# Attention inside a transformer layer: the next head's keys loaded two iterations ahead in four pieces, and a head's values described as 2 KB rows

## The chip, the cores and the metric

The kernel runs on one core of a Trainium2 chip. The metric is the device time in microseconds (us) of one execution; lower is better.

## What the reference computes

The input x has 2 batches of 2048 rows of 512 numbers in fp32. After a layer norm, differential attention with 16 heads of width 32 and a mixture-of-experts block with a shared expert are computed from the normalized rows, and both are added to x. Only the attention is touched here:

```python
attn1 = softmax(q1 @ k1.T / sqrt(32))        # per batch and head, 2048 x 2048
attn2 = softmax(q2 @ k2.T / sqrt(32))
out   = (attn1 - lam[head] * attn2) @ v      # v: 2048 x 32
out   = heads_joined(out) @ o_w.T
```

## The kernel before, in words

The program has five stages, one after the other: `project` (norm, routing, q, k and v, written to the DRAM tensors `qd`, `kd` and `vd`), `attend`, `shared`, `experts` and `finish`. The change is in `attend`.

`attend` runs over 32 heads (2 batches of 16). A head has 4 iterations (`BPB`) of 512 query rows, and an iteration has 4 tiles (`TPB`) of 128 rows. That makes 16 tiles for each head and 512 in all. For each tile, which is called a step here and counted 0 to 15 within a head:

- TensorE makes the scores of both attentions in four halves (`half`, L623), each 1024 columns, into PSUM. VectorE copies each half out with its sign turned and finds the minimum (`lift`, L744). ScalarE takes the exponentials with their sums (`exp`, L710).
- GpSimd scales the second attention by -lambda/sum (L811, L812) and adds it to the first: three quarters of the columns by an accumulating DMA from SBUF to SBUF (L815), the last quarter by itself (L817).
- Three steps later (`TURN`) TensorE transposes the joined tile in four groups (`turn`, L642). The group with n = 1 is the first that waits for the accumulating DMA (`summed[t]`, L639). ScalarE and VectorE copy the groups to SBUF (L701, L754).
- Five and six steps later (`MEET`, `MET`), for each pair of tiles, TensorE multiplies by the values (`meet`, L653); its first group also waits for `v_in`, the landing of the head's values (L651). Then come the copy L728, `fold_o` (L664), the scaling L768 and the store to `od` (L594).

TensorE does these in a fixed order within a step: half 0, turn 0, half 1, turn 1, half 2, (meet), turn 2, (fold), half 3, turn 3. ScalarE's order is the exponentials of the tile before, read 1, the first exponentials of this tile, reads 2 and 3.

All loads are issued by SyncE (SP) in the order of `loads(g, c)`: for each tile t it waits until the scores of that tile in the iteration before are done, and then issues the four query loads of this iteration's tile (L579). The keys of a head are one buffer of two (`k`, second dimension, head % 2) and come in four loads of 512 KB (L574), which are issued ahead of the queries in `loads(g, 0)` at t = 0, after the scores of step 12 of the head before; TensorE waits for all four (`k_in`) ahead of the head's first tile. The values have one buffer. Their load (L584) is issued in `loads(g, 1)` at t = 3, after SP has waited for `av_done`, the last product of the head before, which falls in step 4. The next `meet`, in step 5, needs them. SP's loads share one DMA queue (q1 in the profile), GpSimd's accumulating DMAs use another (q0).

Of the kernel before, what the change touches and what calls it, by code (L numbers as in the profile page):

```python
# [7 lines left out]
F32 = mybir.dt.float32  # L8
# [8 lines left out]
H, DH = 16, 32  # L17
# [4 lines left out]
BPB = S // BLK  # L22
TPB = BLK // P
HEADS = B * H
# [43 lines left out]
def stand(eng, passed):  # L68


    eng.sem_inc(passed, 1)
# [425 lines left out]
def tile_of(i, t, back):  # L497

    d, place = divmod(t - back, TPB)
    if isinstance(i, int) and not 0 <= i + d < ITERS:  # L500
        return None
    return i + d, place


def attend(nc, qd, kd, vd, lam, od):
# [4 lines left out]
    with ExitStack() as ctx:  # L510
# [3 lines left out]
        k = sb("k", [P, 2, 2, S], F32R)  # L514
        v = sb("v", [P, S // P, DH])
        p = [[sb(f"p{m + 1}_{t}", [P, S]) for m in range(2)] for t in range(TPB)]
# [18 lines left out]
        lam_in, consts, iotas, k_in, v_in = map(sem, ("lam_in", "consts", "iotas", "k_in", "v_in"))  # L535
# [25 lines left out]

        @block.sync
        def _(sp):
            def loads(g, c, new_head=None, v_head=None):

                i = g * BPB + c
                for t in range(TPB):
                    if not isinstance(i, int) or i:
                        sp.wait_ge(scores, i * 16 - 16 + 4 * t + 4)
                    if t == 0 and new_head is not None:  # L570
                        for part in range(2):
                            for dup in range(2):
                                r = part * 64 + dup * DH
                                sp.dma_start(k[r:r + DH, bass.ds(new_head % 2, 1), :, :].bitcast(F32).rearrange("p o m t -> p (o m) t"),  # L574
                                             kd[part, bass.ds(new_head * DH, DH), :, :]).then_inc(k_in, 16)
                    for dup in range(2):
                        for part in range(2):
                            r = dup * 64 + part * DH
                            sp.dma_start(q[t][r:r + DH, :, :].bitcast(F32),  # L579
                                         qd[part, bass.ds(g * DH, DH), :, bass.ds(c * BLK + t * P, P)]).then_inc(q_in[t], 16)  # L580
                    if t == 3 and v_head is not None:
                        if not isinstance(v_head, int) or v_head:
                            sp.wait_ge(av_done, v_head * (S // P // 2))
                        sp.dma_start(v[:, :, :], vd[bass.ds(v_head, 1), :, :, :].rearrange("o p t d -> (o p) t d")).then_inc(v_in, 16)  # L584
                    if t % 2:
                        done = tile_of(i, t, TPB + LEAVE)
                        if done:
                            results(done[0], done[1] // 2)

            def results(i, j):  # L590
                sp.wait_ge(o_ready, i * 2 + j + 1)
                stand(sp, passed)
                dst = od[bass.ds(i // (H * BPB), 1), bass.ds(i % BPB, 1), 2 * j:2 * j + 2, :, bass.ds((i // BPB) % H, 1), :]
                sp.dma_start(dst.rearrange("b c t p h d -> (b c h p) t d"), o_out[j][:, :, :])\  # L594
                  .then_inc(o_slot[j], 16)

            sp.dma_start(lamb[:, :], lam.broadcast_to([P, H])).then_inc(lam_in, 16)
            loads(0, 0, new_head=0, v_head=0)
            for c in range(1, BPB):
                loads(0, c)  # L600
            with sp.Fori(1, HEADS) as g:
                loads(g, 0, new_head=g)
                loads(g, 1, v_head=g)
                with sp.Fori(2, BPB) as c:
                    loads(g, c)
            for n in range(PAIRS - 5, PAIRS):
                results(n // 2, n % 2)
            for j in range(2):
                sp.wait_ge(o_slot[j], ITERS * 16 + 16)
# [796 lines left out]
```

## Time and profile before

| what | value |
|---|---|
| time, median of 3 runs | 5021.3 us (5014.39 to 5032.56) |
| the profiled execution's own time | 5021.96 us |
| its span, first to last instruction | 5020.3 us |
| mean granted TensorE clock | 0.957 |
| TensorE (PE) busy | 4440.9 us, 88% |
| VectorE (DVE) busy | 3460.5 us, 69% |
| ScalarE (ACT) busy | 3292.6 us, 66% |
| GpSimd (POOL) busy | 2618.2 us, 52% |
| q0 (accumulating DMAs and GpSimd's others), share of the 16 DMA engines over the span | 41.9% |

The shares are means over five stages. The profile divides the span into instructions by engine and source line, names what ended each wait, and gives the time from the issue of a DMA to its landing. A DMA share of 1 means that all 16 DMA engines moved packets all the time.

### The profile page before, as it was taken

The page shows a single profiled execution, that of the slowest core. Times are in us where ns is not written, and L with a number is a line of the kernel's source. Part 1 is how long each engine was busy: PE and PEld are TensorE (multiplying, and loading weights), DVE is VectorE, ACT ScalarE, POOL GpSimd, SP SyncE. Part 2 cuts the span into 40 slices and gives each one's busy share as a digit, 9 for nine tenths or more (in the row PEclk, how much of TensorE's full clock was granted, in tenths as well). Part 3 has the DMA queues.
Part 4 walks back from the last instruction along what each step waited for, and adds up shares of the span by engine and source line. Part 5 has one row for each costly group of instructions (what it writes and reads, how often), then busy time and mean ns, then how long its engine had stood idle before and what let it go on. Part 6 is the DMA issues. An engine that isn't in the chain of part 4 may idle for free. (4 is left out here: it accounts for less than half of the span.)

```text
span 5020.3 us, 109641 instructions
## 1 busy us (share of the span) xinstructions
PE 4440.9 (88%) x31568; PEld 3292.6 (66%) x31568; DVE 3460.5 (69%) x7046; ACT 3292.6 (66%) x4730; POOL 2618.2 (52%) x3291
## 2 busy tenths in 40 slices
PE   8999788888888888888888888888887999999998
PEld 6888555555555555555555555555556999998776
DVE  4443689998899989998999889998996222321115
ACT  3333688898888888898989888888985211211111
POOL 3222477777777767776777777776773000000110
PEclk9999899999999999999999999999999999998999
DMA  8665688888788888888888878888886010003977
GB/s 279 204 202 197 148 170 167 170 168 178 162 170 167 173 168 168 170 171 174 165 170 170 178 162 170 167 175 167 168 170 152 28 38 36 30 34 132 283 221 277
DMA packets 492334, 815.48 MB, mean 162 GB/s; under 512 B 131315, under 2 KB 339187, under 8 KB 486144
## 3 DMA queue, kind: packets, MB, share of 16 engines
q0 software_dynamic: 89984, 423.99, 41.9%
q1 hardware_dynamic: 381184, 365.72, 25.9%
q10 hardware_dynamic: 21120, 25.17, 1.5%
q8 instruction: 27, 0.44, 0.0%
q14 instruction: 19, 0.16, 0.0%
HBM read 281.50 MB, written 160.71 MB: 88 GB/s over the span
## 5 line engine op out<-in xcount | busy, mean ns | idle before, releaser
L710 ACT ACTIVATE attend_p<-attend_p,attend_nmax 128x2048 f32<-128x2048 f32 x1024 | 2064.5, 2016 | 114.9 <-DVE attend_p L744 114.0
L642 PE MATMUL attend_p_t<-attend_ident,attend_p 128*128 128x128 f32 x8192 | 1314.3, 284 | 476.2 <-ACT attend_aT L701 239.7
L642 PEld LDWEIGHTS attend_p_t<-attend_ident,attend_p 128*128 128x128 f32 x8192 | 960.3, 143 | 1059.6 <-issue 482.1
L623 PE MATMUL attend_p_s<-attend_k,attend_q 128*128 (+1 forms) x4096 | 1491.5, 446 | 25.2 <-DMA attend_q<-qd 21.7
L744 DVE TENSOR_SCALAR_CACHE_REDUCE attend_p<-attend_p_s 128x1024 f32<-128x1024 f32 x1024 | 1244.6, 1215 | 263.5 <-PE attend_p_s L623 263.4
L744 DVE TENSOR_SCALAR_CACHE_REDUCE attend_p<-attend_p_s,attend_low 128x1024 f32<-128x1024 f32 x1024 | 1310.4, 1280 | 106.0 <-PE attend_p_s L623 72.7
L701 ACT ACTIVATE attend_aT<-attend_p_t 128x512 f32<-128x512 f32 x1536 | 866.4, 599 | 288.5 <-PE attend_p_t L642 288.5
L811 POOL TENSOR_SCALAR attend_p<-attend_p,attend_coef 128x1536 f32<-128x1536 f32 x512 | 794.5, 1552 | 107.7 <-POOL attend_coef L808 107.7
L817 POOL TENSOR_TENSOR attend_p<-attend_p 128x512 f32<-128x512 f32 x512 | 807.5, 1577 | 0.0
L623 PEld LDWEIGHTS attend_p_s<-attend_k,attend_q 128*128 128x128 f32 x4096 | 635.8, 195 | 69.6 <-issue 27.4
L653 PE MATMUL attend_p_o<-attend_aT,attend_v 128*32 128x256 f32 x8192 | 574.9, 400 | 1.0 <-ACT attend_o_sb L728 1.0
L815 POOL DMA_DIRECT2D attend_p<-attend_p x512 | 441.7, 863 | 10.1 <-POOL attend_p L812 5.1
L653 PEld LDWEIGHTS attend_p_o<-attend_aT,attend_v 128*32 128x32 f32 x8192 | 219.4, 112 | 290.0 <-issue 163.8
L1073 POOL MEMSET experts_ident<- 128x128 f32 x1 | 0.2, 209 | 766.4 <-POOLq L830 766.4
L805 POOL TENSOR_TENSOR attend_coef<-attend_sums,attend_lamb 128x1 f32<-128x1 f32 x512 | 100.0, 195 | 560.0 <-ACT attend_p L710 559.7
L754 DVE COPY attend_aT<-attend_p_t 128x512 f32<-128x512 f32 x512 | 351.3, 686 | 2.6 <-PE attend_p_t L642 2.6
L812 POOL TENSOR_SCALAR attend_p<-attend_p,attend_coef 128x512 f32<-128x512 f32 x512 | 351.4, 686 | 0.0
L989 DVE SCALAR_TENSOR_TENSOR shared_gg<-shared_th,shared_p_g 128x256 f32<-128x256 f32 x176 | 74.1, 421 | 389.3 <-ACT shared_th L953 389.3
L953 ACT ACTIVATE shared_th<-shared_p_g 128x256 f32<-128x256 f32 x176 | 67.6, 384 | 335.1 <-PE shared_p_g L65 335.1
L214 POOL DMA_INDIRECT xe<-project_xn,project_idx x128 | 124.9, 975 | 310.3 <-DVE project_idx L441 273.7
L334 ACT ACTIVATE project_both<-project_p_proj 128x512 fp32r<-128x512 f32 x128 | 76.4, 598 | 276.7 <-PE project_p_proj L65 273.9
L63 PE MATMUL shared_p_g<-shared_sxT,shared_wg_hi 128*128 128x256 f32 x704 | 198.9, 283 | 18.7 <-DMA shared_sxT<-xnt_d 11.6
(167 smaller groups left out, 6335.6 us busy)
## 6 DMA issues: line engine op xcount, KB each, us to landing
attend_p<-attend_p POOLq DMA_DIRECT2D x512, 768.0 KB, 6.0
attend_k<-kd SPq DMA_DIRECT2D x128, 512.0 KB, 8.2
attend_q<-qd SPq DMA_DIRECT2D x2048, 32.0 KB, 2.5
qd<-project_both SPq DMA_DIRECT2D x64, 512.0 KB, 2.9
kd<-project_both SPq DMA_DIRECT2D x64, 512.0 KB, 2.8
experts_ewg<-in_wge SPq DMA_DIRECT2D x32, 704.0 KB, 6.0
experts_ewu<-in_wue SPq DMA_DIRECT2D x32, 704.0 KB, 7.6
shared_sxT<-xnt_d SPq DMA_DIRECT2D x16, 1024.0 KB, 4.8
```

Source lines behind the costliest of these rows:

```text
L63: pe.matmul(out, a[0], b[0], start=first, stop=False)
L623: last = pe.matmul(p_s[n % 2][:, c * 512:(c + 1) * 512], q[t][:, n // 2, :], k[:, bass.ds((i // BPB) % 2, 1), n // 2, at:at + 512].rearran ...
L642: last = pe.transpose(p_t[n % 2][:, c, :], p[t][0][:, at:at + P], ident[:, :])
L653: last = pe.matmul(p_o[c * DH:(c + 1) * DH, :], v[:, 4 * n + c, :], aT[j][:, 4 * n + c, :], start=(n == 0), stop=(n == 3), tile_position=( ...
L701: act.activation(aT[t // 2][:, 4 * n:4 * n + 4, (t % 2) * P:(t % 2 + 1) * P], p_t[n % 2][:, :, :], ACT.Copy)\
L710: act.activation(p[t][m][:, :], p[t][m][:, :], ACT.Exp, bias=nmax[:, t, m:m + 1], scale=-1.0, accum_out=sums[:, t, m:m + 1]).then_inc(expd, 1)
L744: dve.tensor_scalar(p[t][m][:, at:at + HALF], p_s[n % 2][:, :], -1.0, low[:, t, m:m + 1] if n % 2 else HUGE, ALU.mult, ALU.min, accum_out= ...
L754: dve.tensor_copy(aT[ot // 2][:, 0:4, (ot % 2) * P:(ot % 2 + 1) * P], p_t[0][:, :, :]).then_inc(read_dve, 1)
L811: pool.tensor_scalar(p[t][1][:, SENT:S], p[t][1][:, SENT:S], coef[:, t:t + 1], 1.0, ALU.mult, ALU.mult).then_inc(scaled, 1)
L812: pool.tensor_scalar(p[t][1][:, 0:SENT], p[t][1][:, 0:SENT], coef[:, t:t + 1], 1.0, ALU.mult, ALU.mult).then_inc(scaled, 1)
L815: pool.dma_start(p[t][0][:, SENT:S], p[t][1][:, SENT:S], accum_op=ALU.add).then_inc(summed[t], 16)
L817: pool.tensor_tensor(p[t][0][:, 0:SENT], p[t][0][:, 0:SENT], p[t][1][:, 0:SENT], ALU.add).then_inc(joined, 1)
```

## The change

The four key loads of a head move into a function `load_k(head, part, dup)` with the same addresses. Those of head g + 1 are no longer issued at the start of `loads(g + 1, 0)`, but one by one in `loads(g, 1)`, each behind the four query loads of a tile t, so that SP issues them in steps 1, 2, 3 and 4 of head g. The keys of head 0 are still loaded ahead of everything; those of head 1 come in `loads(0, 1)`. The load of the values stands where it stood, now behind the fourth key load, and both of its sides are written as one run of 512 numbers for each partition, where they were 16 runs of 32 that lie one behind the other.

```diff
+            def load_k(head, part, dup):
+                r = part * 64 + dup * DH
+                sp.dma_start(k[r:r + DH, bass.ds(head % 2, 1), :, :].bitcast(F32).rearrange("p o m t -> p (o m) t"),
+                             kd[part, bass.ds(head * DH, DH), :, :]).then_inc(k_in, 16)
+
+            def loads(g, c, next_head=None, v_head=None):
...
                 for t in range(TPB):
                     if not isinstance(i, int) or i:
                         sp.wait_ge(scores, i * 16 - 16 + 4 * t + 4)
-                    if t == 0 and new_head is not None:
-                        for part in range(2):
-                            for dup in range(2):
-                                r = part * 64 + dup * DH
-                                sp.dma_start(k[...], kd[...]).then_inc(k_in, 16)
                     for dup in range(2):
                         for part in range(2):
...
+                    if next_head is not None:
+                        load_k(next_head, t // 2, t % 2)
                     if t == 3 and v_head is not None:
                         if not isinstance(v_head, int) or v_head:
                             sp.wait_ge(av_done, v_head * (S // P // 2))
-                        sp.dma_start(v[:, :, :], vd[bass.ds(v_head, 1), :, :, :].rearrange("o p t d -> (o p) t d")).then_inc(v_in, 16)
+                        sp.dma_start(v[:, :, :].rearrange("p t d -> p (t d)"),
+                                     vd[bass.ds(v_head, 1), :, :, :].rearrange("o p t d -> (o p) (t d)")).then_inc(v_in, 16)
...
-            loads(0, 0, new_head=0, v_head=0)
-            for c in range(1, BPB):
+            for n in range(4):
+                load_k(0, n // 2, n % 2)
+            loads(0, 0, v_head=0)
+            loads(0, 1, next_head=1)
+            for c in range(2, BPB):
                 loads(0, c)
-            with sp.Fori(1, HEADS) as g:
-                loads(g, 0, new_head=g)
-                loads(g, 1, v_head=g)
+            with sp.Fori(1, HEADS - 1) as g:
+                loads(g, 0)
+                loads(g, 1, next_head=g + 1, v_head=g)
                 with sp.Fori(2, BPB) as c:
                     loads(g, c)
+            loads(HEADS - 1, 0)
+            loads(HEADS - 1, 1, v_head=HEADS - 1)
+            for c in range(2, BPB):
+                loads(HEADS - 1, c)
```

## Rows read from the trace of the kernel before

**Rows 1.** Window: us; PE, PEld, DVE, ACT, POOL busy us; clock; DMA share; GB/s.

```profile
2086.50:2109.60 23.10, 21.04 (x171) 14.31 (x169) 22.68 (x44) 22.46 (x31) 18.94 (x25) 1.00 0.79 161
```

**Rows 2.** Score matmuls, eight a tile, from step 0 of head 1: duration, first and last start.

```profile
L623 PE MATMUL attend_p_s<-attend_k,attend_q x3841: 387/473/776, 648.6 to 3712.7; 128*128 x193
```

**Rows 3.** TensorE in order of time: step 14, then 0, 4 and 5 of the next head.

```profile
2069.23 1.11 PE L642 MATMUL attend_p_t<-attend_ident,attend_p 128*128 128x128 f32 x4 [7.34 <-DMA attend_p<-attend_p]
...
2081.04 0.71 PE L623 MATMUL attend_p_s<-attend_k,attend_q 128*128 x2
...
2104.19 0.71 PE L623 MATMUL attend_p_s<-attend_k,attend_q 128*128 x2
...
2112.08 0.60 PE L642 MATMUL attend_p_t<-attend_ident,attend_p 128*128 128x128 f32 x4
...
2113.07 1.07 PE L653 MATMUL attend_p_o<-attend_aT,attend_v 128*32 128x256 f32 x16
```

**Rows 4.** Waits in attention, summed: us, times, longest.

```profile
PE attend_p_t L642 <- DMA attend_p<-attend_p: 236.3, 37, 8.6
```

**Rows 5.** GpSimd's issues of the accumulating DMA: start, us.

```profile
2054.95 0.85 POOL L815 DMA_DIRECT2D attend_p<-attend_p  x1
...
2105.26 0.88 POOL L815 DMA_DIRECT2D attend_p<-attend_p  x1
...
2111.01 0.85 POOL L815 DMA_DIRECT2D attend_p<-attend_p  x1
```

**Rows 6.** That DMA's landing, us after issue: all 512, then steps 0 to 11.

```profile
DMA to landing us min/median/max: 5.7/6.0/15.4
...
DMA to landing us min/median/max: 5.9/6.0/6.3
```

**Rows 7.** SP's issues in order of time.

```profile
2053.67 2.01 SPq L574 DMA_DIRECT2D attend_k<-kd  x4
...
2104.16 2.63 SPq L579 DMA_DIRECT2D attend_q<-qd  x4
...
2108.54 0.37 SPq L584 DMA_DIRECT2D attend_v<-vd  x1
```

**Rows 8.** DMA packets from 2054.9 to 2061.6, then from 2061.6 to 2068.2.

```profile
DMA packets 174, 1.51 MB, mean 226 GB/s; under 512 B 82, under 2 KB 82, under 8 KB 82
...
q1 hardware_dynamic: 174, 1.51, 103.1%
...
q0 software_dynamic: 130, 0.78, 58.6%
q1 hardware_dynamic: 118, 0.52, 39.1%
```

**Rows 9.** DMA packets from 2107.65 to 2109.4, then from 2109.45 to 2110.85.

```profile
q0 software_dynamic: 64, 0.39, 109.4%
q1 hardware_dynamic: 64, 0.03, 9.4%
...
q0 software_dynamic: 32, 0.20, 96.8%
q1 hardware_dynamic: 16, 0.00, 1.7%
```

**Rows 10.** DMA packets from 2110.95 to 2111.95; then the values' landing, all 32.

```profile
DMA packets 425, 0.32 MB, mean 318 GB/s; under 512 B 235, under 2 KB 297, under 8 KB 425
...
DMA to landing us min/median/max: 3.7/3.8/4.6
```

**Rows 11.** TensorE's clock in windows, and one shorter wait (windows as in rows 1).

```profile
2065.30:2075.50 10.20, 6.27 (x33) 4.06 (x33) 1.74 (x3) 3.18 (x4) 3.44 (x4) 0.50 1.01 205
...
3812.80:3816.20 3.40, 3.40 (x25) 2.17 (x24) 0.00 (x0) 1.13 (x2) 1.06 (x1) 0.50 1.02 202
...
3812.10 0.66 PE L642 MATMUL attend_p_t<-attend_ident,attend_p 128*128 128x128 f32 x4 [1.72 <-DMA attend_p<-attend_p]
```

More of the change, by code:

```diff
@@ L563, in _ @@
         def _(sp):
-            def loads(g, c, new_head=None, v_head=None):
+            def load_k(head, part, dup):
[3 more added lines that the diff above has]
+            def loads(g, c, next_head=None, v_head=None):
                 i = g * BPB + c
@@ L569, in loads @@
                         sp.wait_ge(scores, i * 16 - 16 + 4 * t + 4)
-                    if t == 0 and new_head is not None:
-                        for part in range(2):
-                            for dup in range(2):
-                                r = part * 64 + dup * DH
-                                sp.dma_start(k[r:r + DH, bass.ds(new_head % 2, 1), :, :].bitcast(F32).rearrange("p o m t -> p (o m) t"),
-                                             kd[part, bass.ds(new_head * DH, DH), :, :]).then_inc(k_in, 16)
                     for dup in range(2):
```

## The prediction

> **What bounds the kernel now.** I read the page's busy shares first, then the waits of `attend`, one head in order of time, and the DMA queues around its stall.
>
> In a calm stretch of four tiles, VectorE is busy 22.68 of 23.10 us and ScalarE 22.46, at full TensorE clock [rows 1]. Four tiles take 2104.19 - 2081.04 = 23.15 us [rows 3], so a head without a stall would take 4 x 23.15 = 92.6 us. Real heads take (3712.7 - 648.6) / 30 = 102.1 us: the row spans 30 heads (3841 = 480 x 8 + 1 matmuls) [rows 2]. So 9.5 us a head are lost. The waits name the cause: TensorE waits for the accumulating DMA 236.3 us in 37 waits, up to 8.6 us long [rows 4]. In the head shown, it idles 7.34 us at 2061.9 in step 14 [rows 3].
>
> That DMA was issued at 2054.95 [rows 5] and normally lands 6.0 us later, while the longest took 15.4 [rows 6]. SP had started four key loads at 2053.67 [rows 7]. From 2054.9 to 2061.6 the DMA engines moved nothing of q0: all 174 packets are q1's, 92 of them of 8 KB or more (16 KB each by 1.51 MB / 92), at a full share. In the next 6.6 us the two queues shared the engines at 58.6% and 39.1% [rows 8]. Thus a head's keys hold the engines for 1.031 x 6.7 + 0.391 x 6.6 = 9.5 us, or 2.4 us a piece, and the accumulation stood behind them. TensorE's clock then fell: 0.50 from 2065.3 to 2075.5, its 1.2 GHz level [rows 11]. The stall costs 9.5 in all, the idle time 7.3, so I put the remaining 2.2 us on the clock.
>
> **The change, part by part.** *Removed:* the burst at steps 12 and 13, in 31 heads: 31 x 9.5 = 295 us of loss. The keys' 9.5 us of engine time stay and move to steps 1 to 4.
>
> *Do they fit there?* In a calm stretch the DMA share is 0.79 [rows 1], so a step of 5.8 us leaves 0.21 x 5.8 = 1.2 us free, and a piece wants 2.4. Four pieces do not fit into four steps. SP issues queries for 2.63 us from the start of a step [rows 7], then the piece, at about +2.8 us. The accumulation issued in that step is earlier, at +1.1 (2105.26 against 2104.19), or +1.4 in odd steps (2111.01) [rows 3, 5], and its last packets run until about 2110.8, +6.6 (q0 at 96.8% until 2110.85) [rows 9]. One packet takes 1.094 x 1.75 x 16 / 64 = 0.48 us, and each engine has 128 rows / 16 = 8 of them, 3.8 us, so it starts at about +2.8, or 1.6 us after its issue. Is a later q1 load mixed into a running accumulation? Both are seen. From 2107.65 to 2109.4 the queues moved 64 packets each, one for one. From 2109.45 to 2110.85 q1 moved only 16 (0.20 MB in all, hence no query data), though the last query load and the values had been issued [rows 7, 9]. The piece resembles those later ones most, so I take it to run after the accumulation of its step, in the gap, and 1.2 us into the next one.
>
> *What is late next?* The engines are then never idle from the first piece (ready at about 2086.5 + 4.0) to the end of the values' load, normally 2112.3. These 21.8 us have 0.21 x 21.8 = 4.6 us free, and the keys want 9.5. The end slips by 4.9 us. Last in that line are the values, because SP issues them behind the fourth piece on the same queue. They were issued at 2108.54, landed 3.8 us later at 2112.3 [rows 7, 10], and TensorE used them at 2113.07 [rows 3]: 0.7 us to spare. So TensorE loses 4.9 - 0.7 = 4.2 us a head by step 5. Parts of it come earlier as waits for the accumulations, which have 0.5 to 0.8 us to spare (2111.01 - 5.75 = 2105.26, + 6.0 or 6.3 = 2111.3 to 2111.5, used at 2112.08) [rows 3, 5, 6]. With 1.2 us more of lateness a step, steps 3 to 5 wait 1 to 2 us each. These waits are not additional: what TensorE has lost once also moves its later needs. Upper end of this part: 5.4 us, if one of the four gaps is lost to the queries that come into it first. Lower end: 3.2 us, if an accumulation that a waiting TensorE delays leaves 1 us more free. I take 4.2.
>
> *Clock.* A wait of 1.72 us at 3810.4 was followed by 3.4 us at 0.50 [rows 11]; waits of 1 to 2 us may do that here or not. At 91% busy (21.04 of 23.10 [rows 1]) such a fall costs at most 0.5 x 0.91 x 3.4 = 1.5 us; a fall as long as now costs 2.2. I take 0.8, between nothing and the short fall.
>
> *The values as 2 KB rows.* From 2110.95 to 2111.95, 425 - 297 = 128 packets are of 2 KB to 8 KB [rows 10]; that is 256 KB in one packet for each partition. The load already goes in 2 KB rows: nothing gained.
>
> *SP.* The piece adds about 0.4 us to four steps (0.5 us each for the four now [rows 7]). Behind the piece in step 4 is SP's wait for `av_done`; queries end at 2106.8 and the wait at 2108.5 [rows 7], so the 1.7 us cover it. Behind it in steps 1 to 3 are stores and queries with four steps to spare. Without this cover it would be 0.4 x 31 = 12 us. The start is the same sequence, and the last head loads no keys. The keys now land eight or more steps ahead of their use.
>
> *Sum:* 4.2 + 0.8 = 5.0 us lost a head instead of 9.5: 31 x 4.5 = 140 us saved. From the profiled execution's 5021.96 us (0.7 over the runs' median, so no correction) that gives **4882 us**.
>
> **The rivals.**
>
> *A. The pieces are hidden entirely.* If they were served only in gaps and the values ahead of the fourth, nothing would be lost: 5022 - 295 = 4727 us. For it: the keys have over eight steps. Against it: 2.4 us do not fit into 1.2, and TensorE's needs are met by only 0.5 to 0.8 us.
>
> *B. The values become the new stall.* In step 5 they would meet the accumulation issued at 2111.01, on the engines from about 2112.6. If q1 and q0 alternate packet by packet as from 2107.65 [rows 9], the eight packets of values on each engine (128 / 16) last as long as the accumulation's eight, nearly its whole run, 3.6 of 3.8 us. The values then land 4.9 + 3.6 = 8.5 us late, and TensorE waits 7.8 us a head. With a wait as long as now the clock falls as now, 2.2: together 10.0, 0.5 more than before: 5022 + 16 = 5038 us, and the kernel is slower from 9.5 us on. Without the fall it is 7.8: 5022 - 53 = 4969 us. For it: the one-for-one stretch. Against it: the stretch behind it, and the four key loads, of which three ran whole ahead of an accumulation issued before the fourth [rows 7, 8].
>
> The Trainium skill (DMA: Bandwidth & Descriptors, Queues, rings and completion order) says that each DMA engine takes turns between the queues that have work, a packet at a time. By that rule alone B is the case, with the times just given; the q0-free 6.7 us of rows 8 do not look like turns, the 1.75 us of rows 9 do.
>
> *C. The clock falls as long as now at each head.* Then 4.2 + 2.2 = 6.4 us a head: 5022 - 31 x 3.1 = 4926 us. For it: several waits close together. Against it: none alone is nearly 7 us.
>
> The Trainium skill (TensorE: Matmul & The Clock Gate, Why this matters for your kernels) wants no idle gap above about 3 us between bursts of matmuls. By it, waits of 1 to 2 us would leave the clock alone and the sum be 4.2 a head, 4858 us; the 1.72 us of rows 11 speak against so kind a reading.
>
> *D. The change does not do what it says.* For the values this is what I expect (above). For the keys nothing supports it: the issues move in the program's order.
>
> **How the numbers follow.** Forecast with its own range, 3.2 to 6.4 us lost a head, 4827 to 4926 us (C at its upper end): 0.62. A: 0.10. B: 0.20, half of it slower by over 0.3%, the other half divided between no change and 4969. Something between forecast and B: 0.08. A measurement of this kernel can tell about 0.3% (15 us) from no change. That gives faster 0.83, same 0.07, slower 0.10. The range has to leave out no more than 2 in 10: 4760 (leaving out most of A) to 5030 (leaving out the slower half of B).
>
> **What would show it.** After the change the 7 us wait in step 14 is gone, and head length is 92.6 + 5.0 = 97.6 us. TensorE's waits for the accumulation are in steps 2 to 5, 1 to 2 us each. The accumulation's landing is at most 8 to 9 us, not 15. The values' landing rises from 3.8 to 6 us or more. The DMA share from step 1 to 5 is about 1. The clock is 1.00 for most of a head. Wrong would be: the values landing after 10 us with one wait of 5 us or more in step 5 (B); no wait at all (A); a 16 KB piece and an accumulation mixed in the same microsecond; landings of the values under 3.8 us, if their form mattered.

## The result and the profile after

The changed kernel takes 4966.87 us (median of 4 runs, 4954.84 to 4967.96) against 5018.76 us: a ratio of 0.9887 with a 95% interval of 0.9862 to 0.9911. Repeated on another chip it took 4954.04 us, ratio 0.9862 (0.9845 to 0.9879). The kernel is faster by 1.1 to 1.4%; the forecast was 4882 us, 2.8% faster. So the direction was right, the time lies in the range from 4760 to 5030 us, and the gain is some 52 us where 140 were forecast.

First the page and the score matmuls of heads 1 to 30, which answer to [rows 1, 2] (L632 is the L623 of before), and the time in which `attend` ran with its clock:

```profile
PE 4446.7 (90%) x31568; PEld 3292.9 (66%) x31568; DVE 3465.0 (70%) x7046; ACT 3304.9 (67%) x4730; POOL 2621.7 (53%) x3291
...
DMA packets 492335, 815.48 MB, mean 164 GB/s; under 512 B 131315, under 2 KB 339187, under 8 KB 486144
...
L632 PE MATMUL attend_p_s<-attend_k,attend_q x3841: 387/473/776, 647.8 to 3659.7; 128*128 x193
...
647.80:3659.80 3012.00, 2617.93 (x20163) 1757.36 (x20162) 2728.39 (x5281) 2722.31 (x3601) 2276.10 (x2881) 0.97 0.84 172
```

A head takes (3659.7 - 647.8) / 30 = 100.4 us instead of 102.1, where 97.6 were forecast. That is 1.7 us a head or 54 us over 31 heads, the whole result. A head still loses 100.4 - 92.6 = 7.8 us.

Next the waits of TensorE in `attend` that a DMA ended (us, times, longest). The first answers to [rows 4]:

```profile
PE attend_p_t L651 <- DMA attend_p<-attend_p: 125.6, 115, 3.8
...
PE attend_p_o L662 <- DMA attend_v<-vd: 72.5, 29, 3.7
```

The stall of up to 8.6 us in step 14 is gone. In its place there are three or four waits a head for the accumulating DMA, mostly of about 1 us, the longest 3.8, and one that was not there at all: for the values, 2.5 us each in 29 heads. The accumulating DMA now lands after at most 12.3 us, where 8 to 9 were expected and 15.4 were the longest before. One head shows the order, TensorE in order of time; the head starts at 2056.03, so its steps 2 to 5 start at 2067.66, 2073.45, 2080.72 and 2087.11, and it answers to [rows 3]:

```profile
2070.09 0.65 PE L651 MATMUL attend_p_t<-attend_ident,attend_p 128*128 128x128 f32 x4 [0.31 <-DMA attend_p<-attend_p]
...
2076.91 0.65 PE L651 MATMUL attend_p_t<-attend_ident,attend_p 128*128 128x128 f32 x4 [1.37 <-DMA attend_p<-attend_p]
...
2083.75 0.65 PE L651 MATMUL attend_p_t<-attend_ident,attend_p 128*128 128x128 f32 x4 [1.03 <-DMA attend_p<-attend_p]
...
2090.04 0.65 PE L651 MATMUL attend_p_t<-attend_ident,attend_p 128*128 128x128 f32 x4 [1.00 <-DMA attend_p<-attend_p]
...
2093.98 1.93 PE L662 MATMUL attend_p_o<-attend_aT,attend_v 128*32 128x256 f32 x16 [2.82 <-DMA attend_v<-vd]
...
2099.17 0.92 PE L632 MATMUL attend_p_s<-attend_k,attend_q 128*128 x2
```

SP's issues in the same head, then the landing of the values over all 32 loads (us after issue, min/median/max), which answers to [rows 7, 10]:

```profile
2064.45 0.70 SPq L566 DMA_DIRECT2D attend_k<-kd  x1
...
2084.27 0.52 SPq L566 DMA_DIRECT2D attend_k<-kd  x1
2086.07 0.36 SPq L585 DMA_DIRECT2D attend_v<-vd  x1
...
DMA to landing us min/median/max: 3.8/7.7/10.6
```

In a calm head TensorE uses the values 2113.07 - 2081.04 = 32.03 us after the head's start [rows 3]. Here it is 2093.98 - 2056.03 = 37.95 us, 5.9 us late. They were issued at 2086.07 and landed about 7.8 us later, behind the fourth key piece (2084.27). Their issue was late too: 2086.07 - 2056.03 = 30.04 us after the head's start, against 2108.54 - 2081.04 = 27.50 in the calm head [rows 3, 7]. SP waits ahead of it for `av_done`, the last product of the head before, and TensorE, held up by its own waits for the accumulation, gives that later: its product in step 4 starts at 2084.79 and takes 1.07 us.

Last the clock, a window of TensorE before the values landed and one after (columns as in rows 1):

```profile
2067.00:2090.00 23.00, 18.65 (x138) 11.86 (x137) 20.39 (x42) 21.20 (x28) 18.20 (x22) 1.00 1.07 219
2093.40:2099.80 6.40, 5.82 (x32) 4.20 (x33) 1.48 (x3) 0.84 (x2) 2.69 (x3) 0.51 1.05 217
```

From step 2 on the DMA engines have a share of 1.07, against the 0.79 of a calm stretch. From 2093.4 TensorE's clock is at its 1.2 GHz level, just when it has work again. The head lasts until 2157.0, 101.0 us, so it loses 8.4: 5.9 until the values are used and 2.5 behind that.

### The profile page after: what moved, and what is told of

Read it like the earlier page. It is cut to its first block and busy times, and to the rows that moved or that the text cites. A ratio compares the mean times of both kernels' runs of the same rounds, so it can differ in the third digit from the quotient of the medians.

```text
span 4966.3 us, 109545 instructions
## 1 busy us (share of the span) xinstructions
PE 4446.7 (90%) x31568; PEld 3292.9 (66%) x31568; DVE 3465.0 (70%) x7046; ACT 3304.9 (67%) x4730; POOL 2621.7 (53%) x3291
## 2 busy tenths in 40 slices
DMA packets 492335, 815.48 MB, mean 164 GB/s; under 512 B 131315, under 2 KB 339187, under 8 KB 486144
## 5 line engine op out<-in xcount | busy, mean ns | idle before, releaser
L632 PE MATMUL attend_p_s<-attend_k,attend_q 128*128 (+1 forms) x4096 | 1483.7, 444 | 31.8 <-DMA attend_q<-qd 21.5
L632 PEld LDWEIGHTS attend_p_s<-attend_k,attend_q 128*128 128x128 f32 x4096 | 633.7, 194 | 80.4 <-issue 36.1
L814 POOL TENSOR_TENSOR attend_coef<-attend_sums,attend_lamb 128x1 f32<-128x1 f32 x512 | 101.0, 197 | 489.4 <-ACT attend_p L719 489.1
```

The lines of the kernel that those rows point to most:

```text
L632: last = pe.matmul(p_s[n % 2][:, c * 512:(c + 1) * 512], q[t][:, n // 2, :], k[:, bass.ds((i // BPB) % 2, 1), n // 2, at:at + 512].rearran ...
```

## The experiments

In the tables below "head" is worked out as above, from the first and last start of the 3841 score matmuls, divided by 30, and "lost" is head - 92.6. A time's ratio is to the kernel before on the same chip.

**The form of the values' load**, undone, beside the changed kernel itself:

```diff
-                        sp.dma_start(v[:, :, :].rearrange("p t d -> p (t d)"),
-                                     vd[bass.ds(v_head, 1), :, :, :].rearrange("o p t d -> (o p) (t d)")).then_inc(v_in, 16)
+                        sp.dma_start(v[:, :, :], vd[bass.ds(v_head, 1), :, :, :].rearrange("o p t d -> (o p) t d")).then_inc(v_in, 16)
```

> The change with the values' load written as before, the keys as after. Theory 1 (the keys' pieces alone make the difference, the values went in 2 KB packets already): the same as the changed kernel, 4967 us within 10, and 128 packets of 2 KB for a head's values. Rival (the form of the values' load matters, for good or bad): off 4967 by more than 15 us, and another landing time than the 7.7 us median of the changed kernel.

> The changed kernel itself, beside the others on one chip, and as the partner of the run with the values' load written as before. Both theories: 4950 to 4970 us. If the form of the values' load matters, it stays 15 us or more above that run's 0.9874 of the kernel before; if not, its ratio lies within that interval, 0.9858 to 0.9891.

Measured: 4950.71 us, ratio 0.9874 (0.9858 to 0.9891) with the form undone, and 4954.04 us, ratio 0.9862 (0.9845 to 0.9879) for the change. The intervals overlap; the values land after a median of 7.4 us. The page's counts of packets by size after the change are those of before to one packet (492335 against 492334 in all). The form changed nothing that these runs can tell. The absolute time was 16 us under the 4967 expected, just over the 15 us that the rival asks for. But the changed kernel itself came out 13 us under 4967 in its repetition, so this says nothing of the form; the ratios decide.

**The burst, early.** The keys two iterations ahead, but in one burst: in `loads(g, 2)` all four at t = 0. In this run, and in those with other places and sizes below, SP's loops over the iterations are written out, with the same order of issues otherwise.

```diff
-                        load_k(next_head, t // 2, t % 2)
+                        for n in {(2, 0): [0, 1, 2, 3]}.get((c, t), []):
+                            load_k(next_head, n)
```

> The keys two iterations ahead as in the change, but all four loads in one burst in step 5, as the kernel before issued them in steps 12 and 13. Theory 1 (loading earlier brings nothing, for the keys were never late; the burst's 9.5 us of engine time in front of the accumulations are the cost): the same 9 to 9.5 us lost a head, at step 6 or 7, 5000 to 5025 us. Rival (the nearness to the head's start was part of the cost): 4960 us or less.

Measured: 5030.64 us, ratio 1.0022 (1.0005 to 1.0040), head 102.35 us. TensorE, the one long wait of the head that starts at 1980.1:

```profile
2030.37 1.11 PE L647 MATMUL attend_p_t<-attend_ident,attend_p 128*128 128x128 f32 x4 [7.50 <-DMA attend_p<-attend_p]
```

It is the stall of the kernel before, moved with the loads to step 7. Loading earlier brings nothing by itself; the burst is the cost. The time was 6 us above the range, on a chip where the kernel before took 5021.57 us.

**The floor.** Key loads of heads 2 to 31 left out; both buffers are filled at the start and used in turn, so the output is not the reference's.

```diff
-                        pe.wait_ge(k_in, (i // BPB) * 64 + 64)
+                        pe.wait_ge(k_in, 128)
...
-            loads(0, 1, next_head=1)
+            loads(0, 1)
```

> The changed kernel without the key loads of heads 2 to 31: both key buffers are loaded at the start and used in turn. This is the floor of any placing of the keys. Theory 1: a head takes the 92.6 us of a calm stretch, 4720 us (4710 to 4730), and the values' load costs nothing. Rival (the values' load or the stores lose something of their own): 93.5 us or more, 4750 us.

Measured: 4737.84 us, ratio 0.9434. The score matmuls, then TensorE's clock and the DMA share:

```profile
L632 PE MATMUL attend_p_s<-attend_k,attend_q x3841: 387/473/504, 654.5 to 3429.7; 128*128 x193
...
700.00:3429.00 2729.00, 2487.85 (x19825) 1688.77 (x19825) 2677.75 (x5193) 2651.63 (x3541) 2237.91 (x2833) 1.00 0.80 164
```

A head takes 92.5 us: the head without a stall is as long as the calm steps said, and the values' load costs nothing while no key piece stands near it. The time is 8 us over the range because the eight loads at the start delay the first head (TensorE waits 31.5 us for its first queries instead of 21.5).

**Where the 7.8 us are lost.** First without the values' loads of heads 1 to 31 (`pe.wait_ge(v_in, 16)`, and no `v_head` but 0; every head uses the values of head 0, so the output is not the reference's):

> The changed kernel without the values' loads of heads 1 to 31: all heads use those of head 0, so SP's wait for the last product and the transfer are left out. Theory 1: what steps 2 to 4 lose (2.8 us a head) stays, step 5 loses 0.5 to 1 us for the accumulation instead of 5.0; a head takes 95.7 to 96.5 us, 4815 to 4845 us, and the clock stays at 1.00. Rival (lateness of the engines counts, whoever waits): over 98 us a head, 4890 us or more.

Measured: 4849.52 us, ratio 0.9653 (0.9627 to 0.9679):

```profile
L632 PE MATMUL attend_p_s<-attend_k,attend_q x3841: 387/473/776, 647.3 to 3544.1; 128*128 x193
...
700.00:3544.00 2844.00, 2528.41 (x19815) 1691.11 (x19814) 2678.11 (x5191) 2673.95 (x3537) 2233.18 (x2830) 0.99 0.86 176
```

Head 96.6 us, 4.0 lost, a little over the expectation, with a clock of 0.99. The key pieces in front of the accumulations cost 4.0 us a head, and 3.8 more come only through the values.

Then the fourth piece behind the values' load, still in step 4:

```diff
-                        load_k(next_head, t // 2, t % 2)
+                        if t < 3 or v_head is None:
+                            load_k(next_head, t // 2, t % 2)
...
+                        if next_head is not None:
+                            load_k(next_head, 1, 1)      # behind the values' dma_start
```

> The changed kernel with one piece moved: the fourth key piece is issued behind the values' load instead of ahead of it, still in step 4. Theory 1 (the values are late because they stand last in the line of pieces): they land 2.4 us sooner, about 5.3 us after issue, TensorE's wait for them falls below 1 us, the clock no longer falls, and the fourth piece costs what it costs in the run with steps 5 to 8; a head takes 96 to 97.5 us, 4825 to 4875 us. Rival (the accumulation of the next step alternates with the values, so their order against the piece matters little): a wait of 2 us or more for the values stays and the time is above 4920 us.

Measured: 4888.45 us, ratio 0.9731 (0.9705 to 0.9756), head 97.9 us, 5.3 lost. The values land after a median of 5.5 us and TensorE waits 21.9 us for them in 28 waits, 0.8 us each. The landing came as expected and the rival's 4920 us was not reached, but the time is 13 us over the range: steps 5 and 6 lose 1.4 and 1.5 us, in part for accumulations that now stand behind values and piece. The clock, which was expected to stay up, was at its lower level for 1.6 us a head on average. In five heads it fell only 42 to 44 us after the head's start, and these lost some 3 us behind the use of the values, where the heads without a fall lost about 1.

Then the pieces ahead of their step's query loads instead of behind them, everything else as in the change:

```diff
+                    if next_head is not None:
+                        load_k(next_head, t // 2, t % 2)
                     for dup in range(2):
                         for part in range(2):
...
-                    if next_head is not None:
-                        load_k(next_head, t // 2, t % 2)
```

> The changed kernel with each key piece issued ahead of the four query loads of its step instead of behind them; steps 1 to 4 as in the change, the values still behind the fourth. Theory 1 (the sum of the transfers in front of the values counts, in whatever order, against the time the engines have free): the sum is the same, but the first piece finds one more gap of about 1.2 us, so a head takes 98.8 to 99.5 us instead of 100.4, 4920 to 4940 us. Rival (what counts is that the fourth piece stands directly ahead of the values and behind the accumulation of step 4): the values are late by less than 2 us, 96.5 us a head, 4845 us.

Measured: 4844.82 us, ratio 0.9655 (0.9637 to 0.9673). The score matmuls; SP around the values of one head; TensorE's use of them:

```profile
L632 PE MATMUL attend_p_s<-attend_k,attend_q x3841: 386/473/775, 645.0 to 3528.7; 128*128 x193
...
2016.94 0.33 SPq L566 DMA_DIRECT2D attend_k<-kd  x1
2017.46 4.77 SPq L580 DMA_DIRECT2D attend_q<-qd  x4
2022.49 0.37 SPq L585 DMA_DIRECT2D attend_v<-vd  x1
...
2026.51 0.65 PE L651 MATMUL attend_p_t<-attend_ident,attend_p 128*128 128x128 f32 x4 [1.31 <-DMA attend_p<-attend_p]
...
2027.56 1.07 PE L662 MATMUL attend_p_o<-attend_aT,attend_v 128*32 128x256 f32 x16
```

Head 96.1 us, 3.5 lost: the rival's time to the microsecond, and my theory, by which only the sum of the transfers counts, fell here. The same four pieces lie in the same four steps, but the fourth is issued 5.5 us ahead of the values instead of 1.8. The values are issued as late as in the change, 30.8 us after the head's start on average against 30.3, but they land after a median of 4.5 us and TensorE has no wait for them; the clock is 1.00 over the heads. The 3.5 us that are left are waits for the accumulations in steps 2 to 5. One change of order is worth 4.3 us a head. All four pieces were moved; what the fourth alone gives was not run.

**Other places and sizes.** The pieces in `loads(g, 2)` and `loads(g, 3)`, behind the queries, by a table of (c, t) as in the early burst. Four pieces in steps 5 to 8:

> The same four pieces of 512 KB, one for each step, but in steps 5 to 8, behind the values' load. Theory 1 (the pieces hold the engines 2.4 us each where a step leaves 1.2 free, and the values are last in that line, so TensorE waits for them and its clock falls): the values land after 3.8 us as before, the waits for the accumulating DMA stay, 1.0 to 1.5 us each in four steps; a head takes 96 to 97.5 us instead of 100.4, 4830 to 4877 us. Rival (the lateness is the same wherever the pieces are, only the name of what is waited for changes): 100 us a head, 4955 to 4970 us.

Four in every second step:

> The four pieces of 512 KB in every second step, 5, 7, 9 and 11. Theory 1: two steps leave 2.4 us free, so no lateness is carried from piece to piece; each costs what the first one costs in the changed kernel, 0.5 us; a head takes 94.6 us, 4787 us (4770 to 4810). Rival (what counts is the number and size of pieces that meet an accumulation, each 1 us or more): 96.6 us or more, 4850 us or more.

Eight of 256 KB in steps 5 to 12 (`k_in` then waits for 128 a head):

```diff
+            def load_k(head, n):
+                r, m = n // 2 * DH, n % 2
+                sp.dma_start(k[r:r + DH, bass.ds(head % 2, 1), m, 0:S].bitcast(F32).rearrange("p o t -> p (o t)"),
+                             kd[n // 4, bass.ds(head * DH, DH), m, 0:S]).then_inc(k_in, 16)
```

> Eight pieces of 256 KB (one of the two matrices each), one for each step from 5 to 12. Theory 1: a piece of 1.2 us fits into the 1.2 us free and TensorE's slack of 0.5 to 0.8 us; nothing or 0.1 to 0.2 us for each: a head takes 92.7 to 94.2 us, 4728 to 4775 us. Rival (each piece that meets an accumulation costs a price of its own, as the first one in the changed kernel, 0.5 us): 96.6 us, 4850 us.

The same eight ahead of the query loads:

> Eight pieces of 256 KB in steps 5 to 12, each ahead of its step's query loads. Theory 1: a piece of 1.2 us now falls into the gap ahead of the accumulation, and little is left to gain, 0.1 to 0.4 us of the 0.5 us a head that the same pieces behind the queries lose; 4736 to 4750 us. Rival (behind the queries the piece waits its turn, ahead of them it stands in front of the accumulation): 0.3 us or more a piece, 4800 us or more.

Sixteen of 128 KB, from step 1 on:

> Sixteen pieces of 128 KB (half the columns of one matrix each), one behind the queries of each of steps 1 to 12 and a second one in steps 6, 8, 10 and 12. Theory 1 (what matters is that a step's pieces fit into its 1.2 us free and that none of size stands in front of the values): a single piece of 0.6 us costs nothing, two cost what a half costs; 0 to 0.4 us lost a head, 4725 to 4745 us. Rival (the issue of more transfers by SyncE, or 8 KB rows cut to 4 KB, cost more than the smoother traffic gives): 4750 us or more.

| pieces | time us | ratio (95%) | head us | lost |
|---|---|---|---|---|
| 4, steps 5 to 8 | 4819.66 | 0.9626 (0.9599 to 0.9653) | 95.4 | 2.8 |
| 4, every second step | 4794.42 | 0.9558 (0.9542 to 0.9574) | 94.5 | 1.9 |
| 8, behind the queries | 4747.94 | 0.9476 (0.9457 to 0.9494) | 93.1 | 0.5 |
| 8, ahead of the queries | 4740.53 | 0.9439 (0.9423 to 0.9454) | 93.1 | 0.5 |
| 16, steps 1 to 12 | 4759.66 | 0.9483 (0.9467 to 0.9499) | 93.6 | 1.0 |

With four pieces in steps 5 to 8 the values land after 3.8 us again, and 2.8 us are lost, less than the 3.4 to 4.9 I expected. The clock stayed at 1.00 although TensorE waits for the accumulating DMA in each of four steps, 0.6, 1.0, 1.3 and 0.7 us on average and 2.2 at the longest over heads 1 to 30:

```profile
PE attend_p_t L647 <- DMA attend_p<-attend_p: 110.9, 125, 2.2
...
700.00:3510.00 2810.00, 2513.53 (x19787) 1682.66 (x19786) 2670.42 (x5182) 2672.48 (x3534) 2230.42 (x2827) 1.00 0.88 181
```

Spread over twice the steps they cost 0.5 us each, as expected. Halves fit, and the best kernel, eight halves ahead of the queries, is 5.6% faster than before. Its time is 0.1% above the floor's, but the floor's has the 10 us of the late start in it; a head still loses 0.5 us. That is what it loses with the halves behind the queries as well, where a gain of 0.1 to 0.4 was expected. The ratios differ by 0.4%, on two chips, but the heads do not show it, so I do not call one order better. The sixteen missed their range and came out at the rival's 4750 us or more. A quarter in step 4 again stands in front of the values, which land after a median of 4.9 us, and TensorE waits for them, 28 times:

```profile
PE attend_p_o L658 <- DMA attend_v<-vd: 6.4, 28, 0.3
```

But these waits are only 0.2 us each. SP's instruction that issues the values took a median of 0.91 us here against 0.38 with the halves, which could be about half of the later landing and speaks for the rival's first part, the issues. Step 5 loses 0.57 us on average and step 11, with waits of about 0.3 us for the accumulation, 0.43. I have not shown which of the two, the piece ahead of the values or the number of issues, costs how much.

## Why the prediction was right in its direction and wrong in its size

**What was lost before: right.** 9.5 us a head to the burst, none to late keys. The early burst lost the same, and the floor's head of 92.5 us confirms the 92.6.

**A piece does not fit into a step: right.** Steps 2, 3 and 4 lost 0.5, 1.2 and 1.1 us on average, in waits of about 1 us for the accumulation; 256 KB pieces, which fit, cost next to nothing.

**The values are last in line and become the late one: right**, and confirmed three times: leaving them out gives back 3.8 us, putting the fourth piece behind them 2.5, putting the pieces further ahead of them 4.3.

**The failed step: "The end slips by 4.9 us."** TensorE used the values 6.1 us late on average over 30 heads, not 4.2. In the head shown they landed 6.5 us late. Its account is in two windows, step 1 to the values' landing, before (25.88 us, from 2086.47) and after (32.43 us, from 2061.43), with the shares of q0 and q1:

```profile
q0 software_dynamic: 623, 3.34, 65.9%
q1 hardware_dynamic: 2361, 0.93, 14.2%
```

```profile
q0 software_dynamic: 667, 3.61, 57.5%
q1 hardware_dynamic: 2573, 3.04, 44.0%
```

q1 had 14.2% of 25.88 = 3.7 us of engine time before and 44.0% of 32.43 = 14.3 after, 10.6 more, where I had put the keys' 9.5. q0 had 17.1 and 18.6, 1.6 more: 44 packets of the accumulation of step 5, issued by then, were moved ahead of the end of the values. That is 12.2 us of work more in place of 9.5, against 5.2 us free, with 0.5 us of overlap (the shares add up to 101.5%): 12.2 - 5.2 - 0.5 = 6.5. I had counted what was new and not what a later end lets in. Minus the 0.7 us to spare it makes the 5.9 late of this head, within 0.1. The term is 1.9 us a head too small, 59 us in all.

Over 30 heads the packets tell what grew on q1: the keys' 16 KB rows took 8.9 us of engine time a head, less than the 9.5 I had put, and everything else on q1 1.5 us more for nearly the same bytes. The values' 2 KB rows alone took 1.33 us instead of 0.68, and the 512-byte rows 2.65 instead of 2.15. So the small loads grew between the large rows, not the large rows.

This account is bookkeeping: over a window in which the engines are always busy it has to come out. It says what filled the time, not that every order of the same work would do so. The pieces ahead of the queries, with the same bytes in the same steps, had the values land 3.9 us late on average instead of 6.7. Of the 6.7, 2.8 are the late issue, behind `av_done`, and 3.9 the longer way from issue to landing; the order took 3.3 off the second part. The prediction had neither: it put the values at the end of one line, whatever the order in it.

**The clock: "I take 0.8, between nothing and the short fall."** On average a head lost 1.7 us behind the use of the values. The clock was at its lower level for 5.5 us a head; in heads where it was there for 3.4 us about 1.4 us were lost behind that use, where it was longer about 2.4. It fell near the wait for the values, of 2.82 us in the head shown, on top of 1.00 us just before. I had a wait of 1.72 us with its short fall and one of 7.34 with the long one, and expected only waits of 1 to 2. The term is 0.9 us too small, 28 us in all. That these are the clock's, and not the wait's, two heads of the same run show, in which it fell early and was up again by then: they used the values 6.8 and 6.2 us late and lost nothing behind that use. So the price of the short fall, 1.5, was right. What failed is how often it is paid, in 28 of 30 heads where 0.8 stood for about half, and that the fall was longer in 12 of them. That it comes of the wait for the values being longer than expected is my reading; the length of a wait alone does not decide it, as the last section shows. Together 59 + 28 = 87 us, and 4882 + 87 = 4969 against the measured 4967.

**The rivals.** B's time without the fall, 4969 us, is nearly the one measured, but not for its reasons: it had the values 8.5 us late through a whole accumulation run one for one, and the clock up. They were 6.5 late in the head shown, with 1.6 of that from the accumulation, and the clock fell. That the two times agree is luck. Its place, the values in step 5, was right, and the 4.3 us of the order experiment show that I gave it too little. In the 2.9 us before 2091.9, with the accumulation of step 5 issued at 2087.54, q0 had a share of 3.3%; only then did both queues move:

```profile
q1 hardware_dynamic: 205, 0.45, 88.0%
q0 software_dynamic: 4, 0.02, 3.3%
...
q1 hardware_dynamic: 265, 0.15, 65.1%
q0 software_dynamic: 24, 0.15, 48.9%
```

So in these two windows large rows already under way went first, as in [rows 8], and small ones alternated, as in [rows 9]. The Trainium skill (DMA: Bandwidth & Descriptors, Queues, rings and completion order) has each engine take turns between queues packet by packet, where a packet is typically some 9 to 17 descriptors and so need not be one of the packets that the profile counts. The second of these windows, with both queues moving, fits turns; the first, with 88.0% to 3.3%, does not look so. A is excluded for 512 KB pieces and nearly true for halves. C's price, 6.4 us, was exceeded. D was right for the values and wrong for the keys. The 0.4 us for SP stayed hidden: behind the first head, TensorE waited in no run for keys or queries.

The Trainium skill (TensorE: Matmul & The Clock Gate, Why this matters for your kernels) wants no idle gap over about 3 us between bursts of matmuls. In the head shown a gap of 2.82 us, with 1.00 just before it, had a fall behind it; the four waits a head of 0.6 to 1.3 us with the pieces in steps 5 to 8 had none.

## What to carry to other kernels

A transfer that has much time still costs what it puts in front of those that have none: compare its engine time with what a step leaves free (here 2.4 us against 1.2, and 1.2 fits), and cut it to that size. Look up what the same queue issues next behind it, and how many tenths of a microsecond that one has to spare; issuing each piece ahead of the four small loads of its step, and not behind them, was worth 4.3 us a head, more than the whole change had brought. When you compute by how much the end of a busy stretch slips, add the work that becomes ready during the slip.

## What the runs showed of the hardware that was not expected

With the pieces in steps 5 to 8, waits of 0.6 to 1.3 us on average, up to 2.2, in four steps in a row left TensorE's clock at 2.4 GHz, while 2.8 us after a wait of 1.0 brought it down in the head shown. The length of a wait alone does not decide. In the run with the form of the values' load undone, a head that starts at 1244.37 kept its clock over its whole length with this wait in it, the longest of its waits for a DMA:

```profile
1273.61 0.65 PE L650 MATMUL attend_p_t<-attend_ident,attend_p 128*128 128x128 f32 x4 [2.72 <-DMA attend_p<-attend_p]
...
1244.37:1343.50 99.13, 86.54 (x682) 58.07 (x681) 92.37 (x179) 92.25 (x125) 77.33 (x99) 1.00 0.86 176
```

A 16 KB row of the keys took 1.19 us of one engine in the burst and 1.11 spread among accumulations and queries, where the small rows beside it slowed: a 2 KB row of the values from 0.085 to 0.17 us. Here large rows cost the small ones next to them, not the other way round.
